# The end stage of a fused attention and gated recurrence kernel, written anew

### What is the reference?

```python
x = x + tanh(g_xattn) * attention(layernorm(x), ctx, mask, top 64 of 77)
y = layernorm(x)
def step(c, xt):                     # 4 steps, one for each batch
    ft = sigmoid(xt @ wf.T + c @ uf.T + bf)
    it = sigmoid(xt @ wi.T + c @ ui.T + bi)
    gt = tanh(xt @ wc.T + c @ uc.T + bc)
    return ft * c + it * gt
c_final = scan(step, c0, y)
h = tanh(y @ wo.T + c_final @ uo.T + bo)
return x + tanh(g_ffn) * h
```

### What does the change do?

In the end stage:

- The sums of `hpre` and the state's product are all done by VectorE, which reads the product in PSUM (`add_state`); GpSimd had done 7 of the 16 sums of blocks 0 to 3, from a copy in SBUF (`ustate`) to which the bias had been added.
- The output bias enters that product: one matmul of three bfloat16 parts of the bias starts each `out_state` block. GpSimd makes the three parts (`bias_rows`).
- For the states of pairs 14 and 15 VectorE does the gates' arithmetic in three operations on twice the value, and the copy of the state halves it. Before, GpSimd did this for pair 14, and GpSimd and VectorE for pair 15.
- The last tile's attention is added to `xres` by VectorE from PSUM. The last slot of the pipeline is replaced by explicit code on ACT, PE and VectorE.
- On PE the last y is transposed before the last gate of pair 14; block 2 of `out_state` comes before pair 15's gates. For pair 14 the product y @ wo goes on top of its state product in PSUM; pair 15's goes to another bank.

```diff
-            pipeline(pool, slot, FIRST, LAST, BEGIN, END)
-            new_state(IT - 2)
-            last_sums(1)
-            old_part_of(IT - 1)
-            input_gate(IT - 1)
-            for j in range(2, IB):
-                last_sums(j)
+            pipeline(pool, slot, FIRST, IT, BEGIN, END)
+            bias_rows()
+            slot(IT, 0)
+            inverse_deviation(T - 1, mv2, ve2, rs2, nm2, ln2_var, ln2_eps, rs2_in, rstd2, yhat_in)
...
+            def bias_rows():
+                pool.wait_ge(kept_in, T - 1)
+                nc.gpsimd.tensor_copy(bo_high, brow[:, 2]).then_inc(bo_set, 1)
...
+                nc.gpsimd.tensor_tensor(bo_rest[:, 0], brow[:, 2], bo_high, ALU.subtract).then_inc(bo_set, 1)
...
+                nc.gpsimd.tensor_copy(bo_mid, bo_rest[:, 0]).then_inc(bo_set, 1)
...
+                nc.gpsimd.tensor_tensor(bo_rest[:, 1], bo_rest[:, 0], bo_mid, ALU.subtract).then_inc(bo_set, 1)
...
+                nc.gpsimd.tensor_copy(bo_rows[:], bo_rest[:, 1]).then_inc(bo_set, 1)
...
+                nc.gpsimd.tensor_copy(bo_rows[0:ROW_TILE], bo_high[0:ROW_TILE]).then_inc(bo_set, 1)
+                nc.gpsimd.tensor_copy(bo_rows[ROW_TILE:2 * ROW_TILE], bo_mid[ROW_TILE:2 * ROW_TILE]).then_inc(bo_set, 1)
...
 VectorE
+            def add_state(j, b):
+                k = IB * b + j
+                if b == 0:
+                    dve.wait_ge(u_ps, j + 1)
+                if k == IT - 1:
+                    dve.wait_ge(last_h_copied, 1)
+                else:
+                    dve.wait_ge(gate_done, 4 * (k + 1))
+                nc.vector.tensor_tensor(hpre[:, k], hpre[:, k], state_bank(j).rearrange("p (u d) -> p u d", u=2), ALU.add
+                                        ).then_inc(sum_in, 1)
...
+            def twice_old_part(n):
...
+                nc.vector.scalar_tensor_tensor(gate_in[:, 0].rearrange("p (k n) -> p k n", k=KD),
+                                               gate_in[:, 0].rearrange("p (k n) -> p k n", k=KD), 1.0,
+                                               state[:, :, j * 2 * P:(j + 1) * 2 * P], ALU.add, ALU.mult
+                                               ).then_inc(last_old_part, 1)
+            def twice_state(n):
...
+                nc.vector.scalar_tensor_tensor(gate_in[:, 1], gate_in[:, 1], 1.0, gate_in[:, 2], ALU.add, ALU.mult
+                                               ).then_inc(last_input_part, 1)
...
+                nc.vector.tensor_tensor(state[:, :, j * 2 * P:(j + 1) * 2 * P],
+                                        gate_in[:, 0].rearrange("p (k n) -> p k n", k=KD),
+                                        gate_in[:, 1].rearrange("p (k n) -> p k n", k=KD), ALU.add
+                                        ).then_inc(last_state_in, 1)
...
+            pipeline(dve, slot, FIRST, IT, BEGIN, END)
+            slot(IT, 0)
+            finish(0, 0)
+            finish(0, 1)
+            dve.wait_ge(attn_ps, T)
+            dve.wait_ge(biased, T)
+            nc.vector.scalar_tensor_tensor(xres[:, T - 1], o_ps[:, D:2 * D], tg[:, 0:1], xres[:, T - 1],
+                                           ALU.mult, ALU.add).then_inc(last_x2_in, 1)
...
+            nc.vector.bn_stats(st2[:], xres[:, T - 1]).then_inc(ln2_stat, 1)
...
+            nc.vector.bn_aggr(mv2[:], st2[:]).then_inc(ln2_var, 1)
+            dve.wait_ge(rstd2, T)
+            finish(0, 2)
+            finish(0, 3)
             state_low(1)
+            twice_old_part(0)
...
+            twice_state(0)
             state_low(2)
+            for b in range(B):
+                add_state(1, b)
+            for b in range(B):
+                finish(1, b)
+            for b in range(B - 1):
+                add_state(2, b)
+            twice_old_part(1)
+            finish(2, 0)
+            finish(2, 1)
+            twice_state(1)
             state_low(3)
+            finish(2, 2)
+            add_state(3, 0)
+            add_state(3, 1)
+            finish(2, 3)
+            finish(3, 0)
+            add_state(3, 2)
+            finish(3, 1)
+            add_state(3, 3)
+            finish(3, 2)
+            finish(3, 3)
...
 ACT, after the slots
+            tanhs(0, (2, 3))
+            last_high(1)
...
+            nc.scalar.activation(yhat[:, 1:2], xres[:, T - 1:T, :], ACT.Identity, bias=nm2[:], scale=rs2[:]
+                                 ).then_inc(yhat_in, 1)
+            gate(IT - 2, 1)
...
+            gate(IT - 2, 2)
+            last_high(2)
+            tanhs(1, range(B))
+            act.wait_ge(last_state_in, 1)
+            last_gate(0)
+            tanhs(2, (0,))
+            last_gate(1)
+            tanhs(2, (1,))
+            last_gate(2)
+            tanhs(2, (2,))
+            last_high(3)
+            tanhs(2, (3,))
+            act.wait_ge(out_in_ps, 2)
+            nc.scalar.activation(hpre[:, IT - 1].rearrange("p u d -> p (u d)"), pt_ps[0][:], ACT.Copy
+                                 ).then_inc(last_h_copied, 1)
+            tanhs(3, range(B))
...
 PE
             def out_state(j):
...
+                mm(state_bank(j)[:], first_row[0:3 * ROW_TILE],
+                   bo_rows[0:3 * ROW_TILE].rearrange("p (o d) -> p o d", o=1).broadcast_to([3 * ROW_TILE, 2, D]),
+                   start=True, stop=True)
...
+            gate(last_k - 1, 1, (0, 1))
             turn_yhat(last_k)
+            gate(last_k - 1, 2, (0, 1))
             out_state(1)
...
+            out_state(2)
...
+            pe.wait_ge(sum_in, 3 * B - 1)
+            out_input(state_bank(2), yTh, yTl, start=False, skip_group_check=True).then_inc(out_in_ps, 1)
+            out_input(pt_ps[0], last_yTh, last_yTl).then_inc(out_in_ps, 1)
             out_state(3)
```

More of the change, by code:

```diff
@@ L106 @@
 PART = (2, 2, 0, 1)
-SHARE = (4, 3, 1, 1)
 def there(t, n=T):
@@ L189, in build @@
         gate_in = sb("gate_in", [P, 3, KD * 2 * P])
+        bo_rows = sb("bo_rows", [P, D], BF16)
+        last_yTh, last_yTl = sb("last_yTh", [P, KD, 2, P], F32R), sb("last_yTl", [P, KD, 2, P], F32R)
         stage = hpre[:].rearrange("p i u d -> p (i u d)")
@@ L210, in build @@
         vals = probT[0:NK, 1, 0:8, :].rearrange("p c n -> p (c n)").rearrange("p (b d) -> p b d", b=B)
-        ustate = neg[:].rearrange("p u h n -> p (u h n)")[:, 0:IB * 2 * D]
-        ustate = ustate.rearrange("p (j u d) -> p j u d", j=IB, u=2)
+        spare = neg[:].rearrange("p u h n -> p u (h n)")
+        bo_rest = spare[:, 0, 0:2 * D].rearrange("p (a d) -> p a d", a=2)
+        bo_high, bo_mid = spare[:, 0, 2 * D:5 * D // 2].bitcast(BF16), spare[:, 0, 5 * D // 2:3 * D].bitcast(BF16)
         s_ps = ps("s_ps", [P, 3, 512])
@@ L253, in build @@
             sem("gate_ps"), sem("gate_done"), sem("old_part"), sem("input_part"), sem("state_in"))
-        u_ps, u_in, sum_in, last_sum_in, h_in, fin_in, stored = (
-            sem("u_ps"), sem("u_in"), sem("sum_in"), sem("last_sum_in"), sem("h_in"), sem("fin_in"),
-            sem("stored"))
+        u_ps, sum_in, h_in, fin_in, stored = sem("u_ps"), sem("sum_in"), sem("h_in"), sem("fin_in"), sem("stored")
+        last_x2_in, last_yTh_in, last_yTl_in, bo_set = (
+            sem("last_x2_in"), sem("last_yTh_in"), sem("last_yTl_in"), sem("bo_set"))
+        last_gate_ps, last_gate_done, out_in_ps = sem("last_gate_ps"), sem("last_gate_done"), sem("out_in_ps")
+        last_h_copied = sem("last_h_copied")
+        last_old_part, last_input_part, last_state_in = (
+            sem("last_old_part"), sem("last_input_part"), sem("last_state_in"))
         setup_banks = (o_ps, g_ps)
@@ L478, in state_low @@
                                         ).then_inc(state_l_in, 1)
[L480 to L486, removed]
+            def bias_rows():
+                pool.wait_ge(kept_in, T - 1)
+                nc.gpsimd.tensor_copy(bo_high, brow[:, 2]).then_inc(bo_set, 1)
+                pool.wait_ge(bo_set, 1)
+                nc.gpsimd.tensor_tensor(bo_rest[:, 0], brow[:, 2], bo_high, ALU.subtract).then_inc(bo_set, 1)
+                pool.wait_ge(bo_set, 2)
+                nc.gpsimd.tensor_copy(bo_mid, bo_rest[:, 0]).then_inc(bo_set, 1)
+                pool.wait_ge(bo_set, 3)
+                nc.gpsimd.tensor_tensor(bo_rest[:, 1], bo_rest[:, 0], bo_mid, ALU.subtract).then_inc(bo_set, 1)
+                pool.wait_ge(bo_set, 4)
+                nc.gpsimd.tensor_copy(bo_rows[:], bo_rest[:, 1]).then_inc(bo_set, 1)
+                pool.wait_ge(bo_set, 5)
+                nc.gpsimd.tensor_copy(bo_rows[0:ROW_TILE], bo_high[0:ROW_TILE]).then_inc(bo_set, 1)
+                nc.gpsimd.tensor_copy(bo_rows[ROW_TILE:2 * ROW_TILE], bo_mid[ROW_TILE:2 * ROW_TILE]).then_inc(bo_set, 1)
+                pool.wait_ge(bo_set, 7)
             first_deviations(0)
@@ L636, in slot @@
                 if u == 0 and slot_is(i, IT):
-                    sums(0)
+                    for b in range(B):
+                        add_state(0, b)
                 cv = c_ps[:, 0:H * (DH + 1)].rearrange("p (h d) -> p h d", d=DH + 1)
@@ L661, in slot @@
```

(183 more changed lines are left out.)

### What did one profiled run look like?

How to read it: one execution, slowest core, us unless ns; L and a number is a source line. 1 busy time by engine, 2 the same in 40 slices (tenths; PEclk the granted TensorE clock), 3 DMA queues, 4 the chain that set the end, 5 groups by cost and what they waited for, 6 DMA issues and landing times.

```text
span 516.8 us, 12054 instructions
## 1 busy us (share of the span) xinstructions
PE 454.5 (88%) x3269; PEld 391.5 (76%) x3269; DVE 483.9 (94%) x3387; ACT 304.9 (59%) x634; POOL 336.6 (65%) x465
## 2 busy tenths in 40 slices
PE   7786878989999898989898989989898989699860
PEld 3454757878878787979797878878787978599860
DVE  4799999999999999999999999999999999983776
ACT  3475446666667475665656666667476665537452
POOL 5942886567676767675857767676756574726754
PEclk9977689999999999999999999999999999889995
DMA  8920000000000000000000000000000000000224
GB/s 273 290 68 0 2 1 2 0 3 2 2 1 2 3 2 1 1 2 3 1 2 1 2 1 2 1 2 3 1 2 1 2 1 2 1 1 1 82 83 162
DMA packets 12883, 13.06 MB, mean 25 GB/s; under 512 B 1168, under 2 KB 12688, under 8 KB 12816
## 3 DMA queue, kind: packets, MB, share of 16 engines
q1 hardware_dynamic: 12384, 12.25, 7.5%
q10 hardware_dynamic: 432, 0.05, 0.1%
HBM read 8.10 MB, written 4.19 MB: 24 GB/s over the span
## 4 chain that ended last, share of the span: by engine, by line
DVE 78%; PE 9%; POOL 4%; issue 4%; ACT 3%; DMA 1%; SPq 0%; DVEq 0%; POOLq 0%; ACTq 0%
DVE top L594 25%; DVE neg L600 19%; DVE kept L600 18%; DVE negmin L631 8%; PE g_ps L1083 2%; DVE st L620 2%; DVE xres L688 2%; PE c_ps L1189 1%; PE c_ps L1034 1%; DMA hpre<-w_attn_dram 1%; POOL wfl L361 1%; DVE rden L641 1%; PE s_ps L1132 1%; PE pt_ps L1045 1%; DVE mv L523 1%
## 5 line engine op out<-in xcount | busy, mean ns | idle before, releaser
L594 DVE MAX8 top<-neg 128x8 f32<-128x77 f32 x1024 | 149.4, 227 | 0.4 <-POOL neg L431 0.4
L600 DVE MATCH_REPLACE8 neg<-top,neg 128x77 f32<-128x77 f32 x512 | 107.9, 225 | 0.0
L600 DVE MATCH_REPLACE8 kept<-top,neg 128x77 f32<-128x77 f32 x512 | 107.0, 227 | 0.0
L431 POOL TENSOR_TENSOR neg<-neg,negmin 128x1232 f32<-128x1232 f32 x31 | 69.7, 2249 | 9.9 <-DVE negmin L631 9.8
L1189 PEld LDWEIGHTS c_ps<-vbd,probT 128*128 128x128 f32 (+1 forms) x640 | 76.1, 196 | 0.0
L1189 PE MATMUL c_ps<-vbd,probT 128*128 128x51 f32 (+2 forms) x640 | 76.1, 276 | 0.0
L790 ACT ACTIVATE probT<-pt_ps,escale 128x512 f32<-128x512 f32 x64 | 44.5, 698 | 37.1 <-PE pt_ps L1045 37.1
L405 POOL TENSOR_TENSOR xres<-xres,attn 128x256 f32<-128x256 f32 x32 | 23.5, 733 | 53.3 <-ACT attn L840 53.3
L1132 PE MATMUL s_ps<-kbd,qT 64*128 64x154 f32 (+2 forms) x320 | 57.3, 407 | 0.0
L1045 PE MATMUL pt_ps<-ident,kept 128*128 128x128 f32 x320 | 49.9, 285 | 6.8 <-ACT kept L845 3.1
L1132 PEld LDWEIGHTS s_ps<-kbd,qT 64*128 64x128 f32 (+1 forms) x320 | 33.1, 193 | 22.8 <-issue 18.2
(11 more groups left out here) (178 smaller groups left out, 1227.1 us busy)
## 6 DMA issues: line engine op xcount, KB each, us to landing
xres<-x_dram SPq DMA_DIRECT2D x16, 256.0 KB, 3.8
out_dram<-xres SPq DMA_DIRECT2D x16, 256.0 KB, 2.2
hpre<-w_ffn_dram SPq DMA_DIRECT2D x1, 2048.0 KB, 12.2
hpre<-w_attn_dram SPq DMA_DIRECT2D x2, 256.0 KB, 5.2
brow<-brows_dram SPq DMA_DIRECT2D x1, 384.0 KB, 6.3
hpre<-ctxT_dram SPq DMA_DIRECT2D x1, 308.0 KB, 3.5
wa<-w_attn_dram SPq DMA_DIRECT2D x1, 256.0 KB, 5.6
wa<-w_attn_dram SPq DMA_DIRECT2D x8, 32.0 KB, 5.4
```

The source lines that it names most:

```text
L431: nc.gpsimd.tensor_tensor(neg[:, v], neg[:, v], negmin[:, v].rearrange("p (h o) -> p h o", o=1) .broadcast_to([P, H, NK]), ALU.add).then_i ...
L594: done = nc.vector.max(top[:, h], neg[:, u, h])
L600: done = nc.vector.match_replace(dst[:, u, h], top[:, h], neg[:, u, h], -BIG)
```

### How long did it take before?

| | |
|---|---|
| median of 3 runs | 518.02 us (517.97 to 520.06) |
| the profiled execution, its own time | 518.55 us |
| span of the profiled execution | 516.8 us |
| VectorE (DVE) busy in the span | 483.9 us, 94% |
| TensorE (PE) matmuls busy | 454.5 us, 88% |
| ScalarE (ACT) busy | 304.9 us, 59% |
| GpSimd (POOL) busy | 336.6 us, 65% |
| mean granted TensorE clock | 0.954 of full |
| VectorE's last selection operation ends | 464.0 us |
| VectorE's last operation ends | 512.9 us |

### What was expected?

VectorE's selection work was taken to bound the loop, with the change acting only after it; -5.6 us (tail), +1.3 (later last product) and about 0.3 (start-up) gave -4.0 us: 514.0 us predicted, range 511.3 to 516.3.

### What happened to the run time?

Faster: a run takes 1.6% less time than it did.

The changed kernel takes 511.28 us (median of 4 runs, 509.62 to 513.10), the kernel before 519.04 us in its 4 runs; the ratio is 0.984, with a 95% interval of 0.9805 to 0.9875. The forecast of 514.0 us had the sign and half the size, and its range of 511.3 to 516.3 us just misses the time. It was reckoned from the median of three runs before, 518.02 us, which a fourth run moved to 519.04 us; 1.0 us of the distance between forecast and result is that.

The account below looks back on a forecast made before the run.

Parts of the forecast that it names:

- the tail behind the last product: After TensorE's last product: VectorE needs 4 sums and 5 updates, 6.2 us instead of 11.8, a gain of 5.6 us.
- each tanh waited for a sum on GpSimd: In the last stretch before the change: each tanh waits for one of GpSimd's six sums of 1.62 us each.
- the term for a later last product: At the end of TensorE's products: the last one ends near 502.4 us, 1.3 us later than before the change.
- the inverse deviation of the last tile: Comes about 2.7 us earlier, but TensorE waits for it ahead of state 14's last gate, some 2 us idle.
- its start-up: Between the last product's end and VectorE's nine operations: about 0.3 us added to the forecast.
- The store behind VectorE's end: The last 3.9 us of the span, after VectorE's end at 512.88 us.
- The way to the other side: TensorE's wait and VectorE's fixed order delay the last product to 507.5 us: about 519 us; chance of slower 0.06.
- the estimate of 0.2: The bias matmul costs TensorE about 0.2 us a block, in place of VectorE additions.

### Why the prediction had the direction and only half the size

**The main cause, the tail behind the last product, was right, and so was its size.** The prediction was that VectorE would need 6.2 us after the last product instead of 11.8, because GpSimd's sums are gone. It needs 5.94 us instead of 11.83, and this 5.9 us is most of the measured gain. With only the tail put back in the old manner, and all else new, the stretch is 11.34 us and the kernel takes 517.60 us instead of 511.28.

**Why the tail was long before.** VectorE never stood idle in it before, so the durations and the number of its operations are the whole account.
- Contention, about 5.1 us, is the largest part. While GpSimd was in its sums, VectorE's one sum took 1.74 us where 0.69 us is its time alone, and four of its eight updates came 1.67 us apart where the others came 0.67 us apart: 1.05 + 4 x 1.0 us. A run shows that GpSimd's work alone does this: with five additions on GpSimd that nobody waits for, the tail of the changed kernel is 2.8 us longer. There VectorE's updates, which read two tiles in SBUF, go from 0.74 to 1.32 us on average, and its sums of a tile in SBUF and one in PSUM stay at 0.68 us. The page "SBUF — State Buffer" of the Trainium skill, section "Who interferes with whom", says that a VectorE instruction with two inputs in SBUF contends with a GpSimd instruction that reads SBUF, that one with at most one such input, outside the 2-port modes, does not, and that the ports which the two engines share are an exclusive lock. On who contends, the traces agree: 0.68 us in both cases for the sum from PSUM, 0.74 and 1.75 us for the update. On how long, they agree in part: an update and a GpSimd sum alternated at one common pace of 1.67 us, while 0.67 us between updates and 1.28 us for GpSimd's addition alone make 1.95 us, so the two still overlapped in part.
- The number of operations behind the last product gives the rest. Block 3's bias addition is gone (0.7 us), three of block 2's updates now stand ahead of the product (2.0 us), and VectorE has four sums behind it instead of one (1.8 us more). With the contention that is -5.1 - 0.7 - 2.0 + 1.8 = -6.0 us, where -5.9 us was measured. With all sums moved to VectorE in the kernel before, and nothing else changed, the contention goes too, but the tail shrinks only from 11.83 to 9.81 us, since the added sums stand in it: 1.3 us of block 2's and 1.8 us of block 3's.
- The prediction also named that each tanh waited for a sum on GpSimd. ScalarE did wait so, 4.7 us in sum, but VectorE behind it did not, so this cost nothing directly before. It did when the old tail was put into the changed kernel: there VectorE stood idle for 1.8 us until the first of those tanhs. What GpSimd's sums would cost a kernel without the contention, no run shows.

**The step that failed was the term for a later last product, +1.3 us.** It ended 0.9 us sooner relative to the end of the selection (36.17 us behind it instead of 37.06), 2.2 us off the sum. The prediction let the inverse deviation of the last tile, which three small GpSimd operations end, come 2.7 us earlier and had TensorE idle for 2 us in waiting for it. It came 3.9 us earlier (14.34 us behind the selection's end instead of 18.27), and TensorE waited 0.4 us. The prediction took no account of what had made those three operations slow before: they took 0.63, 0.93 and 0.85 us while VectorE's updates ran beside them. The change puts VectorE's wait for their result in front of its next updates, and they took 0.23, 0.57 and 0.27 us. With that one wait removed from the changed kernel they are back at 0.63, 0.93 and 0.81 us, TensorE waits 1.7 us, and the last product comes 1.3 us later. So 1.3 of the 2.2 us are shown to be this. The other 0.9 us stay open: even without the wait the last product is only 0.4 us later than before, not 1.3 us, and the prediction gives no single times from which to tell where. It had read the rows for VectorE slowed beside GpSimd, and not for GpSimd slowed beside VectorE. In the whole account, the forecast's span was 4.1 us shorter than before and the measured one 8.4 us: 2.2 us of the 4.3 us between them are this term, 0.5 us the stretch from the last product to VectorE's end (6.4 us with its start-up in the forecast, 5.94 measured), 0.8 us the store and 0.8 us the start, the two told next.

**The store behind VectorE's end was taken as unchanged, at 3.9 us, and became 3.1.** Before, the last four updates ended 0.67 us apart, but stores were issued 0.85 us apart, so the last one went out at 514.24 us, 1.36 us behind its update. Now sums stand between the updates, and the last store goes out at 505.76 us, 0.44 us behind its update. With all sums moved in the kernel before, eight updates came 0.67 us apart and the rest of the span after VectorE's end grew to 4.46 us, which fits; no run changed the stores alone.

**The remaining 0.8 us** of the difference between the two profiled executions lie ahead of the end of the selection. The time to the first loads alone differed by 0.5 us. They are not counted as the change's gain.

**The way to the other side did not come about.** The prediction feared that VectorE's one fixed order would hold up the last product. Between 478.3 and 496.5 us TensorE works without a wait, and it waits only 1.0 us before its last block. The bias matmul added 0.23 us to a block where TensorE was already at work, near the estimate of 0.2. In the last block, which starts after a wait, the matmul and the twelve products took 1.83 us where the twelve alone took 1.70 us before.

What also stays open is how the gain ahead of the last product divides between the new arithmetic of the last two states and the new order on TensorE: no run took these apart.

### What carries over to other kernels?

A duration in a trace belongs to the neighbours as well as to the operation. Before moving work between VectorE and GpSimd, look up the same shape with the other engine idle and with it busy, and do so for both engines, small operations on a critical path above all: letting VectorE stand still for 1.4 us gained 1.3 us here. For a tail, count what really must stand behind the last result: moving the sums off GpSimd gave 2.0 us, and it gave 5.9 us together with taking a bias addition, three updates and the rest of block 2's sums out from behind the last product.

### What was not expected of the hardware?

- GpSimd's operations on one element a partition are slowed more than its large ones: three of them took 1.07 us in sum alone and 2.37 us beside VectorE's updates, while its addition of 128x512 went from 1.28 us to 1.63 us on average. Beside VectorE's sums with one input in PSUM the three took 1.08 us, as alone.
- VectorE's update of 128x512 with two inputs in SBUF takes 0.74 us alone and 1.75 us where it alternates with a GpSimd addition, 2.4 times; a sum with one input in PSUM takes 0.68 us in both cases.
- Stores of 256 KB from the one queue went out no closer than 0.84 us apart in the six traces. These rows of the store queue's timeline before show the last two, while the updates ended 0.67 us apart:

```profile
513.39 0.38 SPq L303 DMA_DIRECT2D out_dram<-xres  x1
514.24 0.38 SPq L303 DMA_DIRECT2D out_dram<-xres  x1
```
